# A fused cross-attention and mixture-of-experts layer: spreading the routing weights by DMA and GpSimd instead of TensorE, with the expert stage re-staggered

**Profiler page.** The page is one execution under the profiler, slowest core; times in us unless marked ns, Lnnn a source line. Parts: engine busy times, 40 slices in busy tenths (PEclk is TensorE's granted clock), DMA queues, the critical chain, the costliest instruction groups (busy, mean ns, idle before and its releaser), DMA issues.

```text
span 560.7 us, 11128 instructions
## 1 busy us (share of the span) xinstructions
PE 528.1 (94%) x3392; PEld 418.3 (75%) x3392; DVE 454.3 (81%) x1062; ACT 327.1 (58%) x599; POOL 318.7 (57%) x314
## 2 busy tenths in 40 slices
PE   7989999999999999999999985898999999999996
PEld 4666887887887877878878844786878778787774
DVE  4799887888878878878888798669797797977865
ACT  3567666656756756666666654534645546455463
POOL 3556647647656656666666644645646556455561
PEclk9999999999999999999999998799999999999999
DMA  8131011001101101101100300000000000000001
GB/s 261 41 122 38 7 34 39 22 17 37 33 5 37 37 0 37 37 0 37 37 0 28 119 1 1 1 1 1 2 19 4 15 19 0 19 0 19 19 0 39
DMA packets 10502, 16.62 MB, mean 30 GB/s; under 512 B 1714, under 2 KB 5874, under 8 KB 10354
## 3 DMA queue, kind: packets, MB, share of 16 engines
q1 hardware_dynamic: 9840, 15.05, 8.6%
q10 hardware_dynamic: 642, 1.32, 0.7%
HBM read 14.27 MB, written 2.10 MB: 29 GB/s over the span
## 4 chain that ended last, share of the span: by engine, by line
PE 69%; DVE 17%; issue 6%; POOL 3%; ACT 2%; DMA 1%; DVEq 1%; ACTq 0%; POOLq 0%
PE bank L438 14%; PE bank L440 14%; PE bank L439 14%; PE bank L479 9%; PE bank L499 8%; PE bank L488 5%; DVE keys L1218 4%; PE bank L692 2%; DVE picked L1195 1%; DVE r_lo L940 1%; PE bank L537 1%; PE bank L529 1%; DVE craw L1230 1%; DVE marked L1190 1%; ACT probs L798 1%
## 5 line engine op out<-in xcount | busy, mean ns | idle before, releaser
L412 POOL TENSOR_TENSOR r_lo<-keys,r_hi 128x512 fp32r<-128x512 f32 (+1 forms) x69 | 89.4, 1299 | 84.9 <-ACT r_hi L768 84.9
L940 DVE TENSOR_TENSOR r_lo<-bank,r_hi 128x512 fp32r<-128x512 f32 x128 | 79.5, 683 | 35.2 <-ACT r_hi L768 35.2
L768 ACT ACTIVATE r_hi<-bank 128x512 fp32r<-128x512 f32 (+1 forms) x136 | 70.8, 603 | 62.9 <-PE bank L499 53.2
L342 POOL TENSOR_TENSOR probs<-probs,inv 128x512 f32<-128x512 f32 x62 | 64.5, 1062 | 74.8 <-DVE inv L1034 74.8
L334 POOL TENSOR_TENSOR probs<-probs,row_max 128x512 f32<-128x512 f32 x62 | 64.8, 1046 | 47.2 <-DVE row_max L1018 47.2
L438 PE MATMUL bank<-ct_hi,m_hi 128*128 128x256 f32 x256 | 76.0, 297 | 1.9 <-DVE m_lo L940 1.2
L768 ACT ACTIVATE keys<-bank 128x512 f32<-128x512 f32 x128 | 72.6, 590 | 7.7 <-PE bank L440 6.0
L438 PE MATMUL bank<-r_hi,b_hi 128*128 128x256 f32 x256 | 73.3, 286 | 0.0
L439 PE MATMUL bank<-r_hi,b_lo 128*128 128x256 f32 x256 | 72.9, 285 | 0.0
L440 PE MATMUL bank<-r_lo,b_hi 128*128 128x256 f32 x256 | 72.7, 284 | 0.0
L440 PE MATMUL bank<-ct_lo,m_hi 128*128 128x256 f32 x256 | 72.2, 282 | 0.0
(11 more groups left out here) (139 smaller groups left out, 1283.3 us busy)
## 6 DMA issues: line engine op xcount, KB each, us to landing
craw<-in_ctx SPq DMA_DIRECT2D x32, 128.0 KB, 2.8
ctr<-in_ctx_t SPq DMA_DIRECT2D x16, 128.0 KB, 2.2
xt<-in_x_t SPq DMA_DIRECT2D x16, 128.0 KB, 2.5
out_x<-craw SPq DMA_DIRECT2D x8, 256.0 KB, 2.0
xall<-in_x SPq DMA_DIRECT2D x1, 1536.0 KB, 6.7
keys<-in_w_gate SPq DMA_DIRECT2D x1, 576.0 KB, 3.5
keys<-in_wk ACTq DMA_DIRECT2D x2, 256.0 KB, 4.4
keys<-in_wq SPq DMA_DIRECT2D x2, 256.0 KB, 4.0
```

The costliest lines, as they stand in the source:

```text
L342: nc.gpsimd.tensor_tensor(part, part, inv[:, 8 * half:8 * half + 8].unsqueeze(2).to_broadcast([P, 8, SEQ]), ALU.mult).then_inc(probs_made, 1)
L412: nc.gpsimd.tensor_tensor(hid_lo[0:rows, at], hid[0:rows, at], hid_hi[0:rows, at], ALU.subtract).then_inc(hid_lo_made, 1)
L768: copy = lambda dst, src: nc.scalar.activation(dst, src, ACT.Copy)
L940: sub = lambda dst, a, b: nc.vector.tensor_tensor(dst, a, b, ALU.subtract)
```

**Old kernel.**

| What | Before |
|---|---|
| time, median of 3 runs | 561.25 us (561.11 to 561.52) |
| the profiled execution: its time / its span | 562.57 us / 560.7 us |
| TensorE matmul busy | 528.1 us (94%), 3392 instructions |
| TensorE weight load busy | 418.3 us (75%) |
| VectorE busy | 454.3 us (81%) |
| ScalarE busy | 327.1 us (58%) |
| GpSimd busy | 318.7 us (57%) |
| TensorE busy from 330 to 360 us of the span | 19.1 of 30 us |
| TensorE busy from 390 to 540 us of the span | 143.3 of 150 us |
| mean granted TensorE clock | 0.991 of full speed |

**Reference program.**

```python
x = x + cross_attention(layernorm(x), ctx, mask, causal)      # Wq, Wk, Wv, Wo, bo
h = layernorm(x)
shared = (silu(h @ ws_gate) * (h @ ws_up)) @ ws_down
scores = sigmoid(h @ gate_w.T)
topk_w, topk_idx = top_k(scores, 2)
topk_w = topk_w / (topk_w.sum(-1, keepdims=True) + 1e-20) * 2.5
route = zeros((T, E)).at[arange(T)[:, None], topk_idx].set(topk_w)
g = einsum('th,ehm->etm', h, w_gate)
u = einsum('th,ehm->etm', h, w_up)
eo = einsum('etm,emh->eth', silu(g) * u, w_down)
x = x + einsum('te,eth->th', route, eo) + shared
```

**Change tried.**

- The routing weights are no longer spread by a matmul. They are transposed once for a quad into 16 rows, copied to SBUF, stored to an internal DRAM tensor `routes`, and loaded back as 16 broadcast DMAs for a quad (each copies one expert's row to 64 partitions) into a ring of eight SBUF tiles. GpSimd does the multiplication by them (`scale`). The constant selection matrix (`spread_ones`, `sel`) is gone, and the weights need no split into high and low.
- The low parts of the hidden tiles are made by GpSimd for blocks 0, 2, 4, 6 and by VectorE for the others; before, GpSimd made nearly all.
- Down runs four blocks behind gate and up (`LAG`), with five tiles for hidden values of routed experts and one for the shared.
- The layer norm in front of the experts moves from VectorE (`tensor_scalar`) to ScalarE (an activation with scale and bias), and is done two quads ahead; the logits of the next quad follow block 1, and the choice is cut into pieces at blocks 2 to 5.
- In the last body of attention, the splitting of the expert weights, the first quads' layer norm and logits, and half of the second-last group's head sums are put between the last pairs.

```diff
...
     QUADS = PAIRS // 4
     WARM_UP = 12
-    LAG = 3
...
-        sel_f = craw_flat.rearrange("p (n r) -> p n r", n=8)
...
+        ring = keys_flat[:, 0:4096].rearrange("p (n t) -> p n t", n=8)
...
+        hid_shared = probs[:, 0].rearrange("p h k -> p (h k)")[:, QT:2 * QT]
+        place = lambda n: n % 5 if n < BLOCKS - 1 else 5
+        hid = lambda n: hid_routed[:, n % 5] if n < BLOCKS - 1 else hid_shared
...
+            def route_ready(quad):
+                sp.wait_ge(route_stored, 16 * (quad + 1))
+
+            def load_spread(quad, n):
+                for a in range(2):
+                    sp.dma_start(ring[a * MID:(a + 1) * MID, n, :],
+                                 routes[bass.ds(quad, 1), 2 * n + a, :].to_broadcast([MID, QT])
+                                 ).then_inc(spread_in[n], 16)
+
+            def store_out(quad):
                 sp.wait_ge(out_made, quad + 1)
                 sp.dma_start(out[:, bass.ds(4 * quad, 4), :], out_sb).then_inc(out_stored, 16)
+
+            def quad_body(quad, first):
+                route_ready(quad + 1)
+                for n in range(8):
+                    if n == 7 and not first:
+                        store_out(quad - 1)
+                    sp.wait_ge(scaled, 8 * quad + n + 1)
+                    load_spread(quad + 1, n)
+
+            sp.wait_ge(ffn_lo_made, 4)
+            route_ready(0)
+            for n in range(8):
+                load_spread(0, n)
+            quad_body(0, True)
...
                         shift(pair + 1, (s + 1) % 2, halves)
+                        if last and s == 1:
+                            weight_low(0)
+                        if last and s == 2:
+                            weight_low(2)
                         normalise(pair + 1, (s + 1) % 2, halves)
+                        if last and s == 1:
+                            weight_low(1)
                     if r == 0 and not last:
                         split_ctx_t(group + 2, parity, i + 1)
                     if s == 2 and not last:
                         deviations(i + 1)
...
+                    if last and s == 3:
+                        pool.wait_ge(scores_done, 2 * PAIRS)
+                        nc.gpsimd.memset(route_fill, 0.0).then_inc(route_filled, 1)
...
-                    if last and s == 1:
-                        spread_ones()
...
-            def spread_ones():
-
...
+            def weight_low(k):
+                hi, lo, raw = ffn_parts[k]
+                pool.wait_ge(ffn_hi_made, k + 1)
+                nc.gpsimd.tensor_tensor(lo, raw, hi, ALU.subtract).then_inc(ffn_lo_made, 1)
...
+            def x2_low_first():
+                pool.wait_ge(x2_hi_made, 1)
+                pool.wait_ge(x2_f_made, 1)
+                nc.gpsimd.tensor_tensor(x2_lo[:, 0, :], x2_f, x2_hi[:, 0, :], ALU.subtract).then_inc(x2_lo_made, 1)
+
+            def scale(quad, n):
+                pool.wait_ge(spread_in[n], 32 * (quad + 1))
+                pool.wait_ge(prod_made, BLOCKS * quad + n + 1)
+                at = hid(n)
+                nc.gpsimd.tensor_tensor(at, at, ring[:, n, :], ALU.mult).then_inc(scaled, 1)
 
             def hid_low(quad, n):
-                rows = P if n < BLOCKS - 1 else MID
...
+            def quad_body(quad, last_groups=0):
+                for n in range(BLOCKS - 1):
+                    scale(quad, n)
+                    if n % 2 == 1:
+                        hid_low(quad, n - 1)
...
+                    if last and s == 3:
+                        pe.wait_ge(attn_copied, group - 1)
+                        add_heads(1 - parity, range(8 * r, 8 * r + 8))
...
+                    if last and s == 2:
+                        logits(0, key_bank[0])
...
-                    if last and s == 3:
-                        pe.wait_ge(x2_made, GROUPS - 2)
-                        logits(0, score_bank[0])
+                    if last and s == 1:
+                        pe.wait_ge(keys_copied, 8 * GROUPS)
+                        turn_x2(0, key_bank[0], xn2_first)
...
-            def spread(quad, n):
-
...
+                at_least(pe, prod_made, bank_free if n != 1 else BLOCKS * quad - 1)
+                three(up_bank[q][:], wu_hi[:, n, :], wu_lo[:, n, :], hi, lo).then_inc(up_done, 1)
 
...
+            def quad_body(quad, first, ahead):
                 for n in range(BLOCKS):
-                    if n == 0:
-                        pe.wait_ge(x2_lo_made, quad + 1)
+                    gate_up(quad, n, ahead > 0)
+                    if first and n == 0:
+                        pe.wait_ge(r_lo_made, 4 * PAIRS)
+                        pe.wait_ge(attn_copied, GROUPS - 1)
+                        pe.wait_ge(x2_made, GROUPS - 1)
+                        add_heads(1, range(HEADS // 2))
+                        turn_route(0, route_bank)
+                        add_heads(1, range(HEADS // 2, HEADS))
                     if first and n == 1:
-                        spread(quad, n)
-                        continue_first(quad)
-                        continue
-                    up(quad, n)
-                    if first and n == 0:
-                        rest_of_attention()
-                        up(quad, 1)
-                        turn_route(0, score_bank[0])
-                    elif n == 0:
-                        turn_route(quad, misc)
-                    elif n < BLOCKS - 1:
-                        spread(quad, n)
+                        pe.wait_ge(x2_made, GROUPS - 1)
+                        turn_attn(GROUPS - 1, acc[:, GT:2 * GT])
                     if n >= LAG:
                         down(quad, n - LAG)
                     elif not first:
                         down(quad - 1, BLOCKS - LAG + n)
-                    if n == 0:
-                        spread(quad, n)
-                    if n == 1 and not last:
...
+            def layer_norm2(quad, into):
+                act.wait_ge(rstd2_made, 2 * quad + 2)
+                if not isinstance(quad, int) or quad >= 2:
+                    act.wait_ge(x2t_done, quad)
+                for k in range(4):
+                    last = nc.scalar.activation(into[:, k, :],
+                                                xall[:, bass.ds(4 * quad + k, 1), :].rearrange("p a d -> p (a d)"),
+                                                ACT.Identity,
+                                                bias=shift2[:, bass.ds(4 * quad + k, 1), :].rearrange("p a b -> p (a b)"),
+                                                scale=rstd2[:, bass.ds(4 * quad + k, 1), :].rearrange("p a b -> p (a b)"))
+                last.then_inc(xn2_made, 1)
+
...
+                    if last and s == 1:
+                        act.wait_ge(scores_done, 2 * (PAIRS - 2))
+                        layer_norm2(0, xn2_first)
                     probs_t_high(pair, 0)
                     probs_t_high(pair, 1)
+                    if last and s == 1:
+                        weight_high(0)
+                    if last and s == 2:
+                        weight_high(2)
...
+            def route_out(quad):
                 act.wait_ge(route_turned, quad + 1)
-                copy(route_t, src[:]).then_inc(route_copied, 1)
+                at_least(act, route_stored, 16 * quad)
+                copy(route_t, route_bank[0:EXPERTS, :]).then_inc(route_copied, 1)
+                act.wait_ge(route_copied, quad + 1)
+                act.dma_start(routes[bass.ds(quad, 1)].rearrange("q e t -> (q e) t"), route_t).then_inc(route_stored, 16)
...
                         y_out(quad - 1)
                     silu(quad, n)
                     if first and n == 0:
-                        weight_high(2)
-                        weight_high(3)
                         attn_out(GROUPS - 1)
-                        route_out(0, score_bank[0])
...
+                    if n == 8 and ahead == 2:
+                        x2_high(quad + 2, x2_bank)
                     if n > 0:
                         hid_high(quad, n - 1)
                     elif not first:
                         hid_high(quad - 1, BLOCKS - 1)
-                    if n == 3 and not last:
+                    if n == 2 and ahead >= 1:
                         logit_silus(quad + 1)
-
...
-            def layer_norm2(quad):
-                dve.wait_ge(rstd2_made, 2 * quad + 2)
-                at_least(dve, x2t_done, quad)
-                for k in range(4):
-                    last = nc.vector.tensor_scalar(xn2[:, k, :], flat(xall[:, bass.ds(4 * quad + k, 1), :]),
-                                                   flat(moments2[:, bass.ds(4 * quad + k, 1), 0:1]),
-                                                   flat(rstd2[:, bass.ds(4 * quad + k, 1), :]),
-                                                   ALU.subtract, ALU.mult)
-                last.then_inc(xn2_made, 1)
 
             centre_wq(0)
...
-                    if last and s == 2:
-                        dve.wait_ge(pt_done, 2 * PAIRS - 2)
```

(98 more changed lines are left out.)

295 lines of the change are left out of this document (144 added, 151 removed).

**Predicted.** The prediction took TensorE to set the pace in the expert stage, with small stalls on the engines behind it: 561.25 - 14.7 (spread matmuls) - 3 (waits) - 6 (change of stage) = 537.5 us, range 527 to 549 us.

**After the run.** The kernel now needs 2.7% less time.

The changed kernel takes 546.28 us (median of 4 runs, 545.95 to 548.66) against 561.38 us before on the same chip: a ratio of 0.9726, 95% interval 0.9708 to 0.9744. That is 15.1 us less, where 23.8 us less was forecast. The profiled execution took 545.95 us, its span is 544.2 us.

A forecast was written before the change was run, and what follows sets the result against it.

The forecast's parts named there:

- TensorE sets the pace, and a spread matmul costs 0.23 us of it: Expert stage: TensorE bounds a quad; removing eight spread matmuls at 0.23 us saves 1.84 us a quad, 14.7 us over eight.
- its sum for a quad, 2.24 us: Expert quad: 1.84 us from the removed spread matmuls plus 0.4 us from smaller TensorE waits.
- GpSimd takes twelve instructions of 1.29 us, within a quad of about 21.3 us: Expert quad: eight products and four low parts take 15.5 us, 17 to 18 us with handovers, so GpSimd fits.
- The VectorE relief shrinks TensorE's waits by 0.4 us a quad: Expert quad: VectorE loses products and layer norm, gains four low parts; TensorE's roughly 1 us wait shrinks, 3 us in all.
- The broadcast loads have several blocks to land: Expert stage: routing-weight loads have several blocks to land, and the fourth block of lag covers the longer chain.
- 6 us at the change of stage, 5 of them from moving the weight splits and 2 from the clock, less 1 for the round trip: Attention to experts: 5 us from moving GpSimd's weight splits among the last pairs, 2 us clock, less 1 us first DRAM trip.
- The way to a slower kernel: Expert quads: GpSimd products at 2.0 us make a quad about 24.5 us, time near 565 us; slower by over 0.2%: chance 0.07.

**Why the forecast was right in direction and range and missed 9 of its 24 us.**

**The main cause of the outcome.** Two gains add up. The last pairs, the change of stage and the first quad became 9.6 us shorter, 7.5 us of it ahead of the first expert matmul; of this, filling a wait of TensorE with 24 matmuls of the head sums is worth 3.0 to 4.5 us (with these put back, the kernel took 551.23 us, ratio 0.9806 against 0.9726, or 4.5 us; the two profiled executions, at the same mean clock, differ by 3.0 us). The other seven quads became about 1.0 us shorter each, 23.50 to 22.47 us. The gain in the quads is half of what it could be, because the new work on GpSimd and VectorE collides. With four of five VectorE low parts reading one operand from PSUM, in place of two from SBUF, the kernel took 536.60 us (ratio 0.9550) and a quad 21.3 us. In the forecast's own terms the eight quads were to give 17.7 us and gave 9.0 us (2.1 and 6.9), and the change of stage was to give 6 us and gave 7.5 us: the miss lies in the quads.

**"TensorE sets the pace, and a spread matmul costs 0.23 us of it": wrong as it stood.** With 56 of these matmuls alone left out of the kernel before, a quad fell from 23.50 to 22.67 us, 0.83 us and not 1.84 us, and TensorE's wait for VectorE's choice grew from 1.1 to 1.5 us a quad. With VectorE's second product left out as well it fell to 20.41 us. So the matmuls and VectorE's products were two nearly equal limits, and only the removal of both pays. The change does remove both, which is why the forecast's split of the gain was wrong and its sum for a quad, 2.24 us, was not far from reach.

**"GpSimd takes twelve instructions of 1.29 us, within a quad of about 21.3 us": the step that failed.** The duration came from a kernel in which VectorE's 512-column instructions in the expert stage read one operand from PSUM. The change gives VectorE five such low parts a quad (the forecast counted four) with both operands in SBUF, next to a busier GpSimd. GpSimd's products took 1.48 us in the mean and 1.66 to 1.74 us beside such a low part, and three small choice steps of VectorE took 0.87, 1.30 and 1.31 us, where their like took 0.16, 0.52 and 0.23 us before. Such steps were held up in the kernel before too: two others took 1.13 and 1.11 us there, and one of them, at 1.29 us, is the step by whose starts the forecast read the length of a quad. A quad came to 22.47 us. With the collisions of four low parts removed it was 21.3 us, the forecast's figure, and the time 536.60 us, next to the forecast's 537.5 us. That they meet so closely is in part luck, as the small steps were still long there and the change of stage gave more than forecast. The Trainium skill, "SBUF — State Buffer", section "Who interferes with whom", says that a VectorE instruction with two SBUF inputs contends with a GpSimd instruction that reads SBUF, and one with at most one SBUF input, outside its two-port modes, does not. The trace agrees: moving one operand to PSUM took GpSimd's product from 1.66 to 1.29 us, and the one left unchanged kept 1.68 us.

**"The VectorE relief shrinks TensorE's waits by 0.4 us a quad": wrong sign.** 1.84 us of matmuls went and a quad became 1.03 us shorter. TensorE's idle time rose from 1.03 to 1.47 us a quad, where it was to fall by 0.4; the other 0.4 us stands in its busy time and was not followed. The largest wait, 1.0 us a quad for ScalarE's copy of the output, was a symptom: with that copy put earlier the kernel took 547.24 us (ratio 0.9745), a quad 22.4 to 22.5 us, and the wait turned up in front of another matmul.

**"The broadcast loads have several blocks to land": right, except for the first ones.** From 390 to 520 us GpSimd's idle time of 30.7 us before its products is put down to VectorE for 30.6 us, and to no load, with 128 KB loads landing in 2.9 us. With the shorter quads of the kernel that takes one operand from PSUM, 1.4 us of such idle time is put down to a load. The first round trip was to cost 1 us. In the chain of waits GpSimd's first product starts 5.5 us after ScalarE's copy of the rows ends (358.35 to 363.84 us): 1.62 us for the store, 0.48 and 1.24 us for issuing the first loads and for a load, 2.0 us for which the profile shows no releaser. The first quad became 2.1 us shorter all the same, so most of this was not on TensorE's path; its price there was not measured by itself.

**"6 us at the change of stage, 5 of them from moving the weight splits and 2 from the clock, less 1 for the round trip": the size was low and the main reason wrong.** The stretch to the first expert matmul gave 7.5 us and the first quad 2.1 us. The 2 us for the clock agree with the estimate from the traces: TensorE worked for about 7.3 us at half clock before and for 3.2 us after, 2.0 us less lost, of which 1.3 us lie in the first quad. But putting the weight splits back behind the last pair made the kernel faster still, 542.95 us (ratio 0.9661), 3.6 us better: between the pairs the first split of 2.63 us makes a VectorE subtraction of 0.69 us take 3.08 us, on the path to the last pairs, while behind them GpSimd has idle time. The forecast counted what the move takes off one place and not what it puts on the other. The lower clock from 332.5 us on, behind TensorE's wait of 3.27 us, is gone with the splits put back. What the other moves there bring (the selection matrix no longer built between the last pairs, 3.7 us of GpSimd; the first layer norm on ScalarE; earlier logits) was not tried one by one, and stays open. The trace before has a candidate: TensorE's longest wait there, 5.75 us, ended with VectorE's subtractions, and right ahead of these stood VectorE's layer norm of 1.83 us, which the change moves to ScalarE.

**The way to a slower kernel**, GpSimd's products at 2.0 us, did not come, but the direction of that worry was right: they took 1.48 us, and the price for it was most of the missing gain. (Its sum is a little off: eight quads of 24.5 us and 6 us gained at the change of stage give 563 us, not 565.)

**What to carry to other kernels.**

Before a matmul is priced by its place in TensorE's queue, look how close the next engine is to the same pace. Here removing eight matmuls a quad returned 45% of their price, and removing VectorE's work beside them returned more than the rest. When work moves to GpSimd, count the VectorE instructions beside it that read two operands from SBUF; their durations and GpSimd's both grow, and for the low parts an operand left in PSUM avoided it. Look at small VectorE steps as well: one that takes about as long as a whole GpSimd instruction is held up already. The engine named at TensorE's longest wait need not be the cause: moving ScalarE's copy removed its wait and gained nothing.

**What the runs showed of the hardware.**

- GpSimd and VectorE held each other up in both directions: a GpSimd product of 1.29 us took 1.66 to 1.74 us, a VectorE low part of 0.68 us took 1.11 us, and a VectorE subtraction of 0.69 us that began 0.1 us after a GpSimd instruction of 2.63 us took 3.08 us, ending 0.55 us after it. GpSimd's product took 1.30 us beside a small choice step alone, so the small steps were held up by it and did not hold it up.
- Very small VectorE instructions pay most for their size. The addition of a constant to 128x4 values took 0.16 us at the least and 0.86 us in the median in the changed kernel, 0.16 us in the median before. Max and match-replace steps of similar size stayed at 0.17 us in every kernel whose lines were read here. Two operands in SBUF are not the whole condition: this addition reads one tile, and so did a copy of 128x8 values that took 1.11 us in the kernel before, ending with a GpSimd instruction, and 0.17 us at the least. No run here varied what sets these steps apart.
- The granted clock was at 0.50 from 346 to 352 us of the kernel before, behind 5.75 us without a matmul, and from 332.5 to 335.7 us of the changed kernel, behind 3.27 us without one. Behind a wait of 0.88 us in the same place the stretch was granted 1.00.
- A DRAM round trip for spreading 16 rows over the partitions took 5.5 us from the end of the copy to the first use of the loaded tile, 1.62 us of it for the store. Where it had a quad's time to finish, no wait of the changed kernel from 390 to 520 us is put down to it.
